# A gate that measures its own output, GpSimd low parts in the head, and two mode planes with six mixed tiles in the spectral layers

**Profiler page.** The page is one execution under the profiler, slowest core; times in us unless marked ns, Lnnn a source line. Parts: engine busy times, 40 slices in busy tenths (PEclk is TensorE's granted clock), DMA queues, the critical chain, the costliest instruction groups (busy, mean ns, idle before and its releaser), DMA issues. The chain is left out here.

```text
span 3362.6 us, 46970 instructions
## 1 busy us (share of the span) xinstructions
PE 2772.0 (82%) x18152; PEld 2160.5 (64%) x18152; DVE 1927.8 (57%) x2488; ACT 1445.5 (43%) x2493; POOL 796.7 (24%) x721
## 2 busy tenths in 40 slices
PE   0699996869657598979989998999987589999658
PEld 0244443436445497868888888888886578888435
DVE  5988876735535532234545555454554289999643
ACT  1777775632123122233434343433433266676322
POOL 2988601322214110000000000010000044545310
PEclk9999998979878796787979899897989599999879
DMA  8300005669533365597787889697887645442234
GB/s 201 78 17 8 24 0 146 183 149 196 140 92 86 66 135 137 143 220 192 194 211 184 198 207 223 189 218 186 226 195 193 148 67 89 79 75 50 64 91 96
DMA packets 308798, 453.79 MB, mean 135 GB/s; under 512 B 136630, under 2 KB 255030, under 8 KB 283214
## 3 DMA queue, kind: packets, MB, share of 16 engines
q1 hardware_dynamic: 290823, 414.55, 52.7%
q10 hardware_dynamic: 17280, 31.46, 2.8%
q0 software_dynamic: 496, 5.01, 0.4%
HBM read 277.03 MB, written 172.28 MB: 134 GB/s over the span
## 5 line engine op out<-in xcount | busy, mean ns | idle before, releaser
L1509 ACT ACTIVATE fno_act<-fno_pz 128x320 f32<-128x320 f32 x512 | 225.2, 441 | 729.6 <-PE fno_pz L1427 729.3
L1183 DVE STREAM_TRANSPOSE spec_chan<-spec_form_in 128x1024 f32<-128x1024 f32 x256 | 497.0, 1953 | 17.1 <-DMA spec_form_in<-table_iw_t 17.1
L1427 PE MATMUL fno_pz<-spec_cols,spec_chan 128*128 128x96 f32 x3072 | 416.6, 292 | 0.0
L1393 POOL TENSOR_SCALAR fno_minus<-fno_both 96x960 f32<-96x960 f32 x32 | 83.4, 2606 | 1348.1 <-DVE fno_both L1635 1348.1
L1427 PEld LDWEIGHTS fno_pz<-spec_cols,spec_chan 128*128 128x128 f32 x3072 | 388.8, 204 | 18.6 <-issue 10.8
L1478 PE MATMUL fno_pj<-fno_xm,fno_wt 128*40 128x32 f32 x4608 | 269.2, 228 | 101.7 <-DVE fno_om L1651 79.9
L1457 PE MATMUL fno_pw<-fno_fw,fno_act 128*128 128x96 f32 x2560 | 318.5, 286 | 31.3 <-DVE fno_wfreq L1628 27.1
L1457 PEld LDWEIGHTS fno_pw<-fno_fw,fno_act 128*128 128x128 f32 x2560 | 309.1, 201 | 40.2 <-DVE fno_wfreq L1628 32.7
L1628 DVE COPY fno_wfreq<-fno_pw 128x240 f32<-128x240 f32 x256 | 97.0, 395 | 407.0 <-PE fno_pw L1457 404.6
L1478 PEld LDWEIGHTS fno_pj<-fno_xm,fno_wt 128*40 128x40 f32 x4608 | 247.6, 148 | 124.0 <-issue 114.4
L1767 POOL TENSOR_TENSOR head_hact_lo<-head_hact,head_hact_hi 128x512 fp32r<-128x512 f32 x128 | 236.7, 1854 | 332.9 <-DVE head_hact_hi L1913 332.9
(11 more groups left out here) (197 smaller groups left out, 4881.1 us busy)
## 6 DMA issues: line engine op xcount, KB each, us to landing
scratch_form<-fno_act SPq DMA_DIRECT2D x32, 2560.0 KB, 10.3
spec_form_in<-scratch_form SPq DMA_DIRECT2D x64, 1024.0 KB
scratch_mixed<-fno_om ACTq DMA_DIRECT2D x192, 160.0 KB
fno_wt<-table_mix_w SPq DMA_DIRECT2D x96, 300.0 KB, 12.2
fno_xm<-scratch_modes SPq DMA_DIRECT2D x384, 60.0 KB
fno_coef<-scratch_mixed SPq DMA_DIRECT2D x48, 480.0 KB, 7.6
nca_raw<-scratch_xnp SPq DMA_DIRECT2D x66, 329.7 KB
spec_form_in<-scratch_form SPq DMA_DIRECT2D x32, 512.0 KB
```

Of the source, the lines that this page charges most:

```text
L1183: return nc.vector.transpose(chan[:, to * TR * PIX:(to + 1) * TR * PIX].rearrange("p (h q w) -> p h q w", h=TR, q=4), src)
L1427: mm = nc.tensor.matmul(pz[:, t % 4, m * 96:(m + 1) * 96], left, cols[:, h * CS:h * CS + 96] if layer else wz[:, :], start=m == 0, stop=Tr ...
L1509: nc.scalar.activation(act_b[:, :, 4 * t:4 * t + 4], z, ACT.Silu if n >= UNITS else ACT.Copy).then_inc(a_out, 1)
```

**Timings so far.**

| | before |
|---|---|
| median of 3 runs | 3370.37 us (3367.88 to 3389.7) |
| the profiled execution's own time | 3364.67 us |
| its span in the profile | 3362.6 us |
| busy PE, PEld, DVE | 82%, 64%, 57% |
| busy ACT, POOL | 43%, 24% |
| DMA | 453.79 MB in 308798 packets |
| PE busy, 1500 to 2600 us (spectral layers) | 86 to 96 of each 100 us |
| PE busy, 2800 to 3000 us (head) | 96 of each 100 us, granted clock 1.00 |

**Reference program.**

```python
x = x + L0(gn(x))      # coupled map, cellular automaton, then a learned gate
x = x + L1(gn(x))      # spherical convolution
x = x + L2(gn(x))      # four spectral layers and a head
x = x + L3(gn(x))      # spherical convolution

def gn(v):             # per image, 4 groups of 2 channels
    m, s = mean(v, group), var(v, group)
    return (v - m) / sqrt(s + 1e-5)

# gate of L0 (cm, nc: the two earlier results; xn: gn(x))
g = sigmoid(conv1x1(relu(conv3x3(concat(xn, cm, nc)))))
L0 = g * cm + (1 - g) * nc

# L2, four times (groups G = 4, width 10), modes 2 x 12 rows and 12 columns
xf = rfft2(h)
lo, hi = einsum(xf[:12, :12], w1c), einsum(xf[-12:, :12], w2c)   # complex mixing
h = irfft2(place(lo, hi)) + conv1x1(h, w_w) + w_b                # then a swish
# head
h = swish(conv1x1(h, fc1_w) + fc1_b); L2 = conv1x1(h, fc2_w) + fc2_b
```

**Modification.** Gate: its tiles keep all 15 rows of a window (so the differences come from the loaded windows, not from two more loads), windows have three slots instead of two, and each step also sums its output's rows, centres, squares and sums them again; the mean and variance are finished in the gate, and the `gn1` pass is dropped.

```diff
-    K, M = (R2 + 2) * C, R2 * C
+    K = M = (R2 + 2) * C
+    SLOTS = 3
-                    for i, t in enumerate((cmp_, ncp)):
-                        sp.dma_start(mid[:, v % 2, i, :].rearrange("p (b w) -> p b w", b=B), ...
+                    sp.dma_start(mid[C:C + n * C, v % SLOTS, 1, :], x0[r:r + n]...)
...
+                    nc.gpsimd.tensor_tensor(tile(0), inner(1), inner(2), ALU.subtract)
+                    nc.gpsimd.tensor_tensor(tile(1), tile(1), inner(2), ALU.add)
+                def centre(n):
+                    nc.gpsimd.tensor_scalar(row_mean[...], row_sums[...], 1.0 / W, None, ALU.mult)
+                    nc.gpsimd.tensor_tensor(tile(cen[...]), tile(out[...]), wide(row_mean[...], W, 2), ALU.subtract)
...
+                    nc.vector.reduce_sum(row_sums[:, v, BPB * q:BPB * (q + 1)], out[:, cols]...)
+                    if n >= 2:
+                        sum_squares(n - 2)
...
+                spread_of_rows(nc, dve, row_sums[:, :, :], row_squares[:, :, :], dev[:, :, :], mean, ...)
+                reciprocal_root(nc, dve, small, mean, var, step, rooted, ready)
...
-    group_norm(nc, "gn1", s["x1"], k, dst_stats=s["stats1"])
```

```diff
-XB, OB = 5, 4
+XB, OB = 5, 6
-                    for half in range(2):
-                        for ri in range(2):
-                            sp.dma_start(xm[half * CH:half * CH + CH, c % XB, :, ri, :], modes[1 - half + ri, ...])
+                    for ri in range(2):
+                        sp.dma_start(xm[0:CH, c % XB, :, ri, :], modes[ri, ...]).then_inc(x_in[c % XB], 16)
...
-                    nc.gpsimd.tensor_scalar(minus[:, :, n % 2, :], both[:, :, n % 2, :], -1.0, None, ALU.mult)
+                def turn_modes(c):
+                    x = xm[:, c % XB, :, :, :]
+                    pool.wait_ge(x_in[c % XB], 32 * (c // XB + 1))
+                    nc.gpsimd.tensor_scalar(x[64:64 + CH, :, 0, :], x[0:CH, :, 1, :], -1.0, None, ALU.mult).then_inc(x_full, 1)
+                    nc.gpsimd.tensor_copy(x[64:64 + CH, :, 1, :], x[0:CH, :, 0, :]).then_inc(x_full, 1)
...
-                        for at, row, first, n in PLACES[t]:
+                        for at, row, first, n in PLACES[t][0:len(PLACES[t]) // 2]:      # ScalarE
...
+                def cols_out(u):                                                        # VectorE
+                        for at, row, first, n in PLACES[t][len(PLACES[t]) // 2:]:
+                            op = nc.vector.tensor_copy(cols[0:SB, ...], pj[row:row + SB, ...])
+                        op.then_inc(j_out_v, 1)
```

```diff
-                    pool.wait_ge(f_hi, 2 * n + 2)
-                    nc.gpsimd.tensor_tensor(hpart[1][:, n % 2, 1, :], ..., ALU.subtract).then_inc(f_lo[1], 1)
+                    for s in range(2):
+                        pool.wait_ge(f_hi, 2 * n + s + 1)
+                        nc.gpsimd.tensor_tensor(hpart[1][:, n % 2, s, :], ..., ALU.subtract).then_inc(f_lo[s], 1)
...
-                        dve.wait_ge(f_hi, 2 * e + 1)
-                        nc.vector.tensor_tensor(hpart[1][:, e % 2, 0, :], ..., ALU.subtract).then_inc(f_lo[0], 1)
```

More of the change, by code:

```diff
@@ L165, in laid_out @@
     c["nca_bu"] = col(inp["L0_conv_bu"], R1)
-    m = z(R2 + 2, C, 3, 3, R2, C)
+    m = z(R2 + 2, C, 3, 3, R2 + 2, C)
     w = inp["L0_conv_Wg1"].reshape(C, 3, C, 3, 3)
@@ L169, in laid_out @@
         for y in range(3):
-            m[h + y, :, :, :, h, :] = w[:, :, :, y, :].transpose(2, 1, 3, 0)
-    c["gate_w"] = m.reshape((R2 + 2) * C, 9, R2 * C)
-    m = z(R2, C, R2, C)
+            m[h + y, :, :, :, h + 1, :] = w[:, :, :, y, :].transpose(2, 1, 3, 0)
+    c["gate_w"] = m.reshape((R2 + 2) * C, 9, (R2 + 2) * C)
+    m = z(R2 + 2, C, R2 + 2, C)
     for h in range(R2):
-        m[h, :, h, :] = inp["L0_conv_Wg2"][:, :, 0, 0].T
-    c["gate_u"] = m.reshape(R2 * C, R2 * C)
-    c["gate_b1"], c["gate_b2"] = col(inp["L0_conv_bg1"], R2), col(inp["L0_conv_bg2"], R2)
+        m[h + 1, :, h + 1, :] = inp["L0_conv_Wg2"][:, :, 0, 0].T
+    c["gate_u"] = m.reshape((R2 + 2) * C, (R2 + 2) * C)
+    c["gate_b1"], c["gate_b2"] = col(inp["L0_conv_bg1"], R2 + 2), col(inp["L0_conv_bg2"], R2 + 2)
     for n in (1, 3):
@@ L752, in _, with gate @@
                     sigmoid_of(n)
-def gate(nc, k, xnp, cmp_, ncp, x0, x1):
-    K, M = (R2 + 2) * C, R2 * C
+def gate(nc, k, xnp, cmp_, ncp, x0, x1, stats):
+    K = M = (R2 + 2) * C
+    SLOTS = 3
     with Phase(nc, "gate") as ph:
-        win = ph.sb("win", [K, 2, 3, ROWP], F32R)
-        mid = ph.sb("mid", [M, 2, 3, ROW])
+        win = ph.sb("win", [K, SLOTS, 3, ROWP], F32R)
+        mid = ph.sb("mid", [M, SLOTS, 2, ROW])
         hid = ph.sb("hid", [M, 2, NB])
         g = ph.sb("g", [M, 2, NB])
-        prod = ph.sb("prod", [M, 2, NB])
         out = ph.sb("out", [M, ROW])
         win_hi, wmat_hi = ph.sb("win_hi", [K, 2, 3, ROWP], F32R), ph.sb("wmat_hi", [K, 9, M], F32R)
-        wmat_lo = ph.sb("wmat_lo", [K, 9, M], F32R)
-        wmat, w2mat = ph.sb("wmat", [K, 9, M]), ph.sb("w2mat", [M, M])
+        wmat_lo, w2mat = ph.sb("wmat_lo", [K, 9, M], F32R), ph.sb("w2mat", [M, M])
+        wmat = out[:, 0:9 * M].rearrange("p (t m) -> p t m", m=M)
         b1c, b2c = ph.sb("b1c", [M, 1]), ph.sb("b2c", [M, 1])
-        conv = ph.ps("conv", [M, 4, NB])
+        conv = ph.ps("conv", [128, 4, NB])
         point = ph.ps("point", [M, 4, NB])
+        cen = ph.sb("cen", [M, 2, NB])
+        row_sums, row_squares, dev = (ph.sb(n, [M, WIN2, B]) for n in ("row_sums", "row_squares", "dev"))
+        row_mean, averaged = ph.sb("row_mean", [M, 2, BPB]), ph.sem("averaged")
+        mask, small = ph.sb("mask", [128, 128]), ph.sb("small", [128, 6, B])
+        mean, var = conv[:, 0, 0:B], conv[:, 1, 0:B]
+        summed, centred, squared, sq_summed, mean_done, spread_done, var_done, step, rooted, ready, stats_out = (
+            ph.sem(n) for n in ("summed", "centred", "squared", "sq_summed", "mean_done", "spread_done", "var_done", "step", "rooted", "ready", "stats_out"))
         tables, zeroed, stored = ph.sem("tables"), ph.sem("zeroed"), ph.sem("stored")
-        loaded = [[ph.sem(f"loaded{s}{src}") for src in range(3)] for s in range(2)]
+        loaded = [[ph.sem(f"loaded{s}{src}") for src in range(3)] for s in range(SLOTS)]
         split_hi, split_lo, weights_split = ph.sem("split_hi"), ph.sem("split_lo"), ph.sem("weights_split")
-        mids = [ph.sem("mids0"), ph.sem("mids1")]
+        mids = [ph.sem(f"mids{s}") for s in range(SLOTS)]
         conv_done, hid_ready, point_done, g_ready, scaled, out_ready, diff_ready = (
@@ L802, in store @@
                     sp.wait_ge(out_ready, (v + 1) * NQ)
-                    sp.dma_start(x1[r:r + n].rearrange("h c f -> (h c) f"), out[0:n * C, :]).then_inc(stored, 16)
+                    sp.dma_start(x1[r:r + n].rearrange("h c f -> (h c) f"), out[C:C + n * C, :]).then_inc(stored, 16)
+                sp.dma_start(wmat[:, :, :], k["gate_w"]).then_inc(tables, 16)
+                for dst, src in ((b1c, "gate_b1"), (w2mat, "gate_u"), (b2c, "gate_b2"), (mask, "gatemask")):
+                    sp.dma_start(dst[:, :], k[src]).then_inc(tables, 16)
@@ L805, in _ @@
                 load(0)
-                for dst, src in ((b1c, "gate_b1"), (w2mat, "gate_u"), (b2c, "gate_b2")):
-                    sp.dma_start(dst[:, :], k[src]).then_inc(tables, 16)
-                sp.wait_ge(zeroed, 2)
+                sp.wait_ge(zeroed, SLOTS)
                 load_mid(0)
-                load(1)
-                load_mid(1)
+                for v in range(1, SLOTS):
+                    load(v)
+                    load_mid(v)
                 for v in range(WIN2):
-                    if v + 2 < WIN2:
+                    if v + SLOTS < WIN2:
@@ L814, in _ @@
                         sp.wait_ge(conv_done, (v + 1) * NQ)
-                        load(v + 2)
+                        load(v + SLOTS)
                     store(v)
-                    if v + 2 < WIN2:
-                        load_mid(v + 2)
+                    if v + SLOTS < WIN2:
+                        load_mid(v + SLOTS)
+                sp.wait_ge(ready, 2)
+                sp.dma_start(stats, small[:, 3:5, :]).then_inc(stats_out, 16)
                 sp.wait_ge(stored, 16 * WIN2)
+                sp.wait_ge(stats_out, 16)
@@ L821, in _ @@
             @block.gpsimd
             def _(pool):
[L823 to L831, removed]
+                for s in range(SLOTS):
+                    nc.gpsimd.memset(mid[:, s, 1, :], 0.0).then_inc(zeroed, 1)
@@ new lines, in differences @@
+                def differences(v):
+                    s = v % SLOTS
+                    inner = lambda src: win[:, s, src, :].bitcast(F32).rearrange("p (b w) -> p b w", b=B)[:, :, 1:W + 1]
+                    tile = lambda i: mid[:, s, i, :].rearrange("p (b w) -> p b w", b=B)
+                    pool.wait_ge(loaded[s][1], 16 * (v // SLOTS + 1))
+                    pool.wait_ge(loaded[s][2], 16 * (v // SLOTS + 1))
+                    if v >= SLOTS:
```

(115 more changed lines are left out.)

51 lines of the change are left out of this document (26 added, 25 removed).

**Forecast.** TensorE was taken to set the pace in the spectral layers and be nearly full in the head. Savings of 30, 10, 65, 25, 45 and 5 us sum to 180 us, giving 3190 us, between 3090 and 3280 us.

**After the run.** Faster: a run takes 5.9% less time than it did.

The changed kernel takes 3176.12 us, median of 4 runs (3164.88 to 3186.44); the kernel before took 3372.51 us (median of 4 runs, one more than in the table above). The ratio is 0.941, 95% interval 0.936 to 0.946. The profiled execution took 3186.44 us, with a span of 3184.4 us, 178.2 us under that of before; busy PE, PEld and DVE are 85%, 66% and 63%, and 423.48 MB went in 242229 DMA packets. Executions of one kernel differ by some 20 us, so the 178 us between the two profiled executions and the 196 us between the medians are the same change.

The account below looks back on a forecast made before the run.

Parts of the forecast that it names:

- The separate normalisation goes: Gate's end: the separate normalisation pass gives way to a tail of 10 to 12 us, some 30 us off the path.
- The gate's dropped loads: Gate: two strided loads fewer per window, counted at another 10 us.
- the reductions fall on a VectorE that is not the limit: Gate: the new row reductions load VectorE, which does not set the pace there; no time was put on them.
- The three terms of the spectral layers: Spectral layers: 65 us of waits for mixed tiles, 25 us by shared row copies, 45 us by the clock.
- waits for mixed tiles: Spectral layers: six tiles and fewer mode transfers remove 65 us of TensorE's 79.9 us wait before the mix products.
- shared row copies: Inverse transform of the spectral layers: sharing the copies takes 25 us from TensorE's 28.7 us wait.
- the clock: Spectral layers: without stalls TensorE's clock no longer falls to its lower level, 45 us back.
- GpSimd's turning of the modes stays ahead of the mix: Spectral layers: GpSimd turns modes five chunks ahead of the mix products; no time was put on it.
- The head: Head: GpSimd does two low parts per tile, each subtraction shrinking without VectorE's own beside it; 5 us gained.
- The feared other side: Stores stay DMA-bound, GpSimd limits the head (40 to 60 us dearer) and delays VectorE: about 3410 us; slower by over 1%, 0.05.

**Why the prediction was right.**

**The main cause** of the 196 us is the ring of mixed tiles in the spectral layers: with six tiles in place of four and nothing else, the kernel before went from 3383 to 3275 us on the same chip, and with four tiles put back the changed kernel went from 3176 to 3284 us (taken in two sessions, so good to some 10 us). Mixed tiles leave through a DMA, and the program writes a tile again only when its store has landed. With four places TensorE waited 79.9 us for VectorE's tiles, and VectorE waited 161.9 us for stores. With six places and nothing else changed these waits were 31.5 and 28.4 us.

**The wait costs twice.** After a wait of 6.71 us in the kernel before the granted clock was 0.50, and 24 mix products took 1.78 us where they had taken 1.14 us just before it. With six places and nothing else changed, TensorE's wait fell by 48 us and its busy time for the same products in the layers by 34 us (1301.6 to 1267.8 us). The Trainium skill states on its page "TensorE: Matmul & The Clock Gate", section "What's actually happening", that the throttled state is the default and that activity releases it; the traces here agree with 0.88 granted in the layers with four tiles and 0.91 with six.

The terms one by one, predicted and measured:

- *The separate normalisation goes, 30 us less.* Right: from the gate's last output to the next stage's first tile it is 31.6 us less. The pass stood between the two stages, so its length (42.1 us from the gate's last output to the copy of the mean) less that of the new tail (10.1 us) counted whole.
- *The gate's dropped loads, 10 us.* Wrong: the gate ended 2.1 us sooner. The step that failed is that the loads set the gate's pace. TensorE sets it: it is busy 154 of the 178 us from 720 to 898 us in both kernels, and its waits between the gate's first and last output were for VectorE's low parts of a window, 6.7 us before and 4.7 us after. That is the 2 us by which this stretch shrank (140.5 to 138.6 us). The loads were not put back alone, so how the 2 us divide between them, the third slot and the new reductions is open. That the reductions fall on a VectorE that is not the limit held: its busy time in the 178 us rose from 93 to 135 us. Toward the gate's end its hidden tiles come every 7.3 us, each after a wait of 3 us for TensorE; timeline of VectorE in the gate after:

```profile
869.72 0.75 DVE L870 TENSOR_SCALAR gate_hid<-gate_conv,gate_b1c 120x512 f32<-120x512 f32 x1 [3.01 <-PE gate_conv L942]
...
877.04 0.75 DVE L870 TENSOR_SCALAR gate_hid<-gate_conv,gate_b1c 120x512 f32<-120x512 f32 x1 [3.00 <-PE gate_conv L942]
...
884.34 0.75 DVE L870 TENSOR_SCALAR gate_hid<-gate_conv,gate_b1c 120x512 f32<-120x512 f32 x1 [2.92 <-PE gate_conv L942]
```

- *The three terms of the spectral layers: waits for mixed tiles 65 us, shared row copies 25 us, the clock 45 us; 135 us in all.* Somewhat too high: the layers became 126.4 us shorter. The division was off. TensorE's idle time, put at 90 us, fell by 53 us; its busy time for the same products, put at 45 us, fell by 73 us as the granted clock rose from 0.88 to 0.93.
- *Within them, the waits for mixed tiles* fell by 53 us (79.9 to 26.9 us, the last mix included). The ring did most of it: six tiles alone brought the wait to 31.5 us, two mode planes with four tiles and unshared copies left 62.3 us.
- *Within them, the shared row copies:* the wait in the inverse transform fell by 15 us only (28.8 to 13.8 us). But with all copies put back on ScalarE the layers were 40.6 us longer, 9 us of it idle time and 31 us busy time at a lower granted clock (0.92 against 0.93). The prediction took the wait alone for the price of the copies. This 40.6 us holds with six tiles; with four it was 20.8 us.
- *GpSimd's turning of the modes stays ahead of the mix.* Right: TensorE's mix products waited at most 0.5 us for it in the changed kernel.
- *The head, 5 us.* Too low: 10 us. With VectorE's subtraction put back the head took 459.6 us again. GpSimd's subtraction fell from 1854 to 1362 ns once VectorE's own was gone, so two take 2.7 us and fit in a tile's 3.5 us (448.1 us over 128 tiles). TensorE's wait for GpSimd's low parts fell from 16.9 to 4.8 us, which is the gain; the row of the kernel before:

```profile
L1815 PE MATMUL head_po<-head_hact_hi,head_f2p 128*128 128x512 f32 x256 | 102.7, 401 | 17.7 <-POOL head_hact_lo L1767 16.9 <-DVE head_hact_lo L1915 0.8
```

- *Not in the sum:* the last mix became 10 us shorter, again by the ring (11.4 us with six tiles alone).

The mechanisms held, but that the sum of 180 us came so close to the 178 us between the profiles (196 us between the medians) is in part luck, since the errors lie on both sides: the gate's loads and the spectral layers were put 17 us too high, the normalisation, the head and the last mix 17 us too low, and the spherical convolution, not in the sum, became 3 us longer. The feared other side did not come: the stores were not held by DMA bandwidth (with six tiles alone DMA was busier in the layers, 0.80 against 0.76, and still the wait went), and GpSimd did not become the head's limit.

**What to carry to other kernels.**

Where an engine waits for a tile whose earlier contents are still on their way out, count how many tiles lie between the write and the next use of the same place, and set their time against the store's landing; two more tiles were worth 3% of this kernel and 73 us of its spectral layers, where the saved traffic, without the two tiles and the shared copies, took 16 us off them. Price a wait of TensorE with what follows it: behind one of 6.71 us the products ran at half the clock. Before counting time for a load that goes, look at which engine the steady steps wait for: here it was TensorE, and the whole change of the gate before its last output was worth 2 us.

**What the runs showed of the hardware.**

In the gate, VectorE's operations with both operands in SBUF that start beside a GpSimd operation on two SBUF operands wait for its end. Timeline of VectorE in the gate after, and of GpSimd in the same stretch:

```profile
825.61 4.13 DVE L899 TENSOR_TENSOR gate_g<-gate_g,gate_mid 120x512 f32<-120x512 f32 x1 [0.83 <-ACT gate_g L975]
829.77 4.59 DVE L905 TENSOR_TENSOR gate_out<-gate_g,gate_mid 120x512 f32<-120x512 f32 x1
```

```profile
824.55 4.64 POOL L841 TENSOR_TENSOR gate_mid<-gate_win 120x2048 f32<-120x2048 f32 x1
829.15 4.66 POOL L843 TENSOR_TENSOR gate_mid<-gate_mid,gate_win 120x2048 f32<-120x2048 f32 x1
```

Both VectorE operations take 0.69 us elsewhere; here each ends some 0.55 us after the GpSimd operation beside it (829.74 after 829.19, 834.36 after 833.81), so its work seems to have begun only when that was done. The Trainium skill's page "GPSIMD Engine Reference", section "Key points", states what fits this: GpSimd shares its SBUF interfaces with VectorE and contends with instructions that run in a 2-port performance mode or have two SBUF inputs; the trace agrees with the times above. The wait goes the other way as well: GpSimd's row mean of 120 x 8 took 2.20 us beside a VectorE subtraction of 2.35 us (from 821.27 and 821.03 us), 0.23 us elsewhere. In the head VectorE's cast, with one operand, rose from 456 to 648 ns on average when GpSimd took both subtractions, and went back to 456 ns with VectorE's subtraction put back.

On GpSimd the negation of a 40 x 384 tile took 1211 ns on average and the plain copy of one 497 ns, 96 of each; the old negation of 96 x 960 had taken 2606 ns.

The clock also fell behind some short waits. Timeline of TensorE in the spectral layers after:

```profile
1992.88 1.12 PE L1549 MATMUL fno_pj<-fno_xm,fno_wt 128*40 128x32 f32 x24 [1.27 <-DVE fno_om L1735]
...
1995.26 1.81 PE L1549 MATMUL fno_pj<-fno_xm,fno_wt 128*40 128x32 f32 x24
```

The wait was 1.27 us, and one group later the products ran at the lower clock (granted 0.50). Waits of 1.25, 1.66 and 1.78 us in this kernel were followed in the same way; waits of 1.12, 1.15 and 1.33 us in the kernel before were not, the clock staying at 1.00 behind them. So the length of the wait does not tell alone, and what else decides was not tried.
